# Another order of the parts on all five engines of a one-layer language-model tower

## The chip, the cores and the metric

One core of a Trainium2 chip runs the whole kernel. The metric is the device time in microseconds (us); lower is better. The core has five engines that run their own instruction streams and meet only at semaphores: TensorE (PE, matmuls and transposes), VectorE (DVE), ScalarE (ACT), GpSimd (POOL) and SyncE (SP), which here only issues DMAs. PEld is TensorE's weight load, which runs beside its matmuls.

## The reference

Tokens `x` (32 sequences of 512) are hashed with their predecessors into 262,144 buckets, the 128-wide rows are gathered and projected to 256. Then come an mLSTM block and a mixture-of-experts block, each on a normalised input and each added to its input:

```python
ids = hash_ids(token_ids, N_BUCKETS)
h = emb_weight[ids] @ proj_weight.T * scale
h = h + mlstm(layernorm(h))     # 8 heads; gates i, f with soft cap 15; recurrence over 512 steps,
                                # C = f*C + i*k v^T, n = f*n + i*k, h_t = q C / max(|q n|, exp(-m)),
                                # then a layer norm, a sigmoid output gate and Wout
h = h + ffn(layernorm(h))       # s = sigmoid(x @ enc_W + enc_b); cont = s @ s2c_W + s2c_b
                                # logits = tanh(cont @ rW1 + rb1) @ rW2 + rb2; top 2 of 8 experts
                                # relu(cont @ We1 + be1) @ We2 + be2, mixed by the gates
                                # sigmoid(o @ c2s_W + c2s_b) -> sigmoid(. @ dec_W + dec_b) -> layernorm * ln_g + ln_b
```

## The kernel before, in words

One sequence is a batch `b` (512 tokens as 4 tiles of 128). Its work is cut into named parts, and every engine has a function for its share of a part. A part's letter says at which stage it is: `g` gather, `h` head (projections, gates, q and k, decay exponents), `c` the recurrence in chunks of 64 steps, `t` output projection and norm, `f` router, `x` experts and decoder, `l` last norm and store. The stages of several batches run side by side: in one step an engine works on `g` of batch b+3, `h` of b+2, `c` of b+1, `t` and `f` of b, `x` of b-1 and `l` of b-2 (`AHEAD`).

What sets the order within a step is the table `ORDER`, written out by hand: one list of parts for each engine, gone through from first to last in every step (`run_step`). Every engine runs its instructions strictly in this order, and waits at semaphores for what others must have done. Six steps are written out at the start and five at the end, and a hardware loop (`Fori`) runs two steps per turn between them (`run_all`).

The parts of which the prediction speaks:

- Experts. TensorE `x_exp n` makes 128 hidden rows of expert chunk n (L1255, L1256) in one of two banks, Y0 and Y1, by turns; VectorE `x_exp n` (L1008) takes it from there, applies the rectifier and the gate `gb`, and writes `hid`. TensorE may start `x_exp n` only when VectorE has done `x_exp n-2`. TensorE `x_sec j` (L1267) multiplies the chunks 2j and 2j+1 of `hid` and needs VectorE's `x_exp 2j+1`.
- Recurrence. SyncE `c_gw0`, `c_gw1` (L393) fill `W` with the gate rows of chunks 0, 1 and of 2, 3 (two DMAs each, from the DRAM copy `gd`); `c_dr` (L378) loads the decay rows `decT`, from `gdec`, which `h_dw` (L370, four DMAs) has written. GpSimd `c_mask n` (L494) adds the causal mask, ScalarE `c_exp n` (L608) the exponential, VectorE `c_p n` (L847) multiplies by the scores, TensorE `c_head` (L1186) uses them. TensorE `c_us n` (L1161, L1167) makes the state updates and scores, VectorE `c_u` (L856, L859) runs the state on, GpSimd `c_bd` (L507) spreads it, GpSimd `c_qd` (L501) makes `qd` out of `decT`, and TensorE `c_int n` (L1176) uses both.
- Last norm. VectorE `l_st` (L1025 to L1033) takes the statistics, GpSimd `l_st` (L524) the root, VectorE `l_norm` (L1038) normalises `z`, GpSimd `l_gain` (L528, L530) applies gain and bias, VectorE `l_sum` (L1044) adds the residual, SyncE `l_store` (L413) stores.
- Second norm. VectorE `t_y` (L920), `t_st` (L926 to L934), GpSimd `t_st` (L519), VectorE `t_xn` (L940), TensorE `t_xnT` (L1211).
- Gates. VectorE `f_top`, `f_gate` (L959 to L993) make the gates `g`, TensorE `f_gT` (L1244) turns them, VectorE `f_gT` (L999) copies them, SyncE `f_gs` (L401) and `f_gates` (L408) send them through DRAM and back into `gb` on all partitions. VectorE `c_norm` is L906, VectorE `h_q` L784. GpSimd `g_rows` (L451) gathers, and GpSimd `h_vh` (L468 to L475) scales v.

Of the kernel before, what the change touches and what calls it, by code (L numbers as in the profile page):

```python
# [66 lines left out]
def tower(nc, A, out):  # L67
    with ExitStack() as ctx:
# [211 lines left out]
        def order(names):  # L280

            return [(n.rstrip("0123456789"), *(int(d) for d in (n[len(n.rstrip("0123456789")):],) if d)) for n in names.split()]

        ORDER = {
            "pe": order(
# [6 lines left out]
                "x_sec7 f_logit h_q x_c2s0 x_c2s1 x_c2s2 x_c2s3 f_gT h_gates x_dec0 h_carry h_k c_hoT h_back x_dec1 "  # L292
                "h_ex h_sg"),
            "dve": order(
# [3 lines left out]
                "f_gate h_fi h_q f_gT h_F c_norm h_m h_dcin h_G h_ex x_dec0 c_hoT0 x_dec1 c_hoT1"),  # L298
            "act": order(
# [3 lines left out]
            "pool": order(  # L303
                "c_mask0 l_st c_bd1 c_mask1 c_qd c_bd2 l_gain c_mask2 c_mask3 c_bd3 c_bd4 c_bd5 c_bd6 t_st c_bd7 "
                "g_rows c_norm h_st h_vh h_wv"),
            "sync": order(
                "c_gw0 c_dr c_gw1 l_store f_gs f_gates h_gd h_dw"),
        }

        def run_step(name, parts, b, u, half):  # L310
# [1031 lines left out]
```

## Time and profile before

| | us |
|---|---|
| median of 3 runs (2325.91 to 2343.37) | 2336.54 |
| the profiled execution | 2339.31 |
| its span | 2337.5 |
| TensorE busy in it | 2099.5 (90%) |
| VectorE busy | 1725.3 (74%) |
| GpSimd busy | 1046.8 (45%) |
| ScalarE busy | 956.9 (41%) |

The rows of the trace count from the start of the span. In a timeline a row gives the start, the duration, the engine, line, operation, output and inputs, how many instructions were merged, and in brackets how long the engine had been idle before it and what released it. "issue" there means that the engine waited for nothing that the profile shows. The granted clock of TensorE is a share of full speed.

### The profile page before, as it was taken

How to read it: one execution, taken by the hardware profiler on the slowest of the kernel's cores; microseconds unless marked ns; L12 is line 12 of the kernel's file. 1: busy time of each engine (PE TensorE's matmuls, PEld its weight loads, DVE VectorE, ACT ScalarE, POOL GpSimd, SP SyncE). 2: the span in 40 equal slices, each digit the busy share in tenths (PEclk: the TensorE clock that was granted, in tenths of full speed). 3: DMA queues.
4: the chain of work that ended last, by engine and by line, in shares of the span. 5: the costliest groups of instructions: out<-in, count | busy, mean ns of one | idle time of the engine just before them, and what ended most of it. 6: DMA issues, size and time to landing. Idle time of an engine off the chain costs nothing.

```text
span 2337.5 us, 46633 instructions
## 1 busy us (share of the span) xinstructions
PE 2099.5 (90%) x14243; PEld 1394.1 (60%) x14243; DVE 1725.3 (74%) x4723; ACT 956.9 (41%) x2561; POOL 1046.8 (45%) x1166
## 2 busy tenths in 40 slices
PE   3579999999999999999999999999999999999986
PEld 2456656665665666566666666566666656665553
DVE  3456777777777778778777777877787887777754
ACT  0344444443344444344444434444434444443321
POOL 2443554445454434545444545543454554344311
PEclk8579999999999999999999999999999999999998
DMA  3112222211222221122222122222112222211211
GB/s 94 33 33 69 78 76 72 74 55 38 78 78 74 69 70 60 42 79 77 75 69 66 41 65 79 76 70 75 56 43 73 79 75 68 78 53 35 73 49 52
DMA packets 66524, 151.68 MB, mean 65 GB/s; under 512 B 12136, under 2 KB 46704, under 8 KB 62064
## 3 DMA queue, kind: packets, MB, share of 16 engines
q1 hardware_dynamic: 62192, 140.23, 18.9%
q0 software_dynamic: 4096, 8.40, 1.4%
q8 instruction: 137, 2.24, 0.4%
q14 instruction: 99, 0.81, 0.1%
HBM read 122.38 MB, written 26.21 MB: 64 GB/s over the span
## 4 chain that ended last, share of the span: by engine, by line
PE 61%; DVE 16%; issue 8%; DMA 5%; SPq 4%; ACT 2%; POOL 2%; DVEq 0%; POOLq 0%; ACTq 0%
PE Y L1267 9%; PE Y L1283 6%; PE X L269 6%; PE X L271 5%; PE X L270 5%; PE X L1227 5%; PE Y L1255 5%; DMA W<-gd 4%; PE X L1186 4%; DVE z L1038 3%; PE Y L1256 3%; SPq L370 3%; PE X L1176 3%; PE X L1167 2%; PE X L1161 2%
## 5 line engine op out<-in xcount | busy, mean ns | idle before, releaser
L1008 DVE SCALAR_TENSOR_TENSOR hid<-Y,be1n,gb 128x512 f32<-128x512 f32 x512 | 367.0, 744 | 123.2 <-PE Y L1256 110.7
L608 ACT ACTIVATE W<-W,acol 128x64 f32<-128x64 f32 x1024 | 258.0, 335 | 431.3 <-POOL W L494 431.3
L1267 PE MATMUL Y<-hid,we 128*64 128x512 f32 x1024 | 290.6, 649 | 91.3 <-DVE hid L1008 91.3
L1255 PE MATMUL Y<-conth,we 128*128 128x512 f32 x512 | 251.9, 492 | 20.2 <-issue 14.7
L494 POOL TENSOR_TENSOR W<-W,future 128x512 f32<-128x512 f32 x128 | 167.5, 1320 | 156.5 <-DMA W<-gd 156.5
L1283 PE MATMUL Y<-decw,hid 128*128 128x256 f32 x1024 | 234.5, 382 | 1.5 <-ACT hid L651 1.5
L507 POOL TENSOR_TENSOR cbd<-cst,blockmask 128x264 f32<-128x264 f32 x224 | 192.2, 863 | 58.5 <-PE X L1176 29.1
L1256 PE MATMUL Y<-contl,we 128*128 128x512 f32 x512 | 212.8, 416 | 0.0
L1283 PEld LDWEIGHTS Y<-decw,hid 128*128 128x128 f32 x1024 | 189.6, 190 | 26.7 <-ACT hid L651 2.5
L1186 PEld LDWEIGHTS X<-vh,W 128*64 128x64 f32 x4096 | 161.8, 142 | 73.1 <-issue 53.8
L1255 PEld LDWEIGHTS Y<-conth,we 128*128 128x128 f32 x512 | 103.4, 202 | 141.6 <-DVE hid L1008 70.4
L1267 PEld LDWEIGHTS Y<-hid,we 128*64 128x64 f32 x1024 | 52.6, 139 | 185.7 <-DVE hid L1008 123.1
L514 POOL TENSOR_TENSOR rs<-vareps,mhalf 128x4 f32<-128x4 f32 x32 | 33.3, 1042 | 277.9 <-DVE vareps L901 277.9
L1186 PE MATMUL X<-vh,W 128*64 128x33 f32 x4096 | 155.1, 223 | 0.0
L482 POOL TENSOR_TENSOR wv<-exs,rs 128x32 f32<-128x32 f32 x32 | 10.4, 325 | 321.7 <-ACT dcol L602 321.7
L451 POOL DMA_INDIRECT e<-in_emb,idxs x128 | 128.0, 1000 | 58.4 <-issue 31.1
L1038 DVE TENSOR_SCALAR z<-z,mvf,rs 128x256 f32<-128x256 f32 x128 | 123.7, 1026 | 30.9 <-POOL rs L524 30.8
L473 POOL TENSOR_SCALAR vh<-v,rs,rsr 128x256 f32<-128x256 f32 x256 | 141.4, 565 | 7.2 <-POOL rsr L468 7.2
L632 ACT ACTIVATE sp<-X,encb 128x512 f32<-128x512 f32 x128 | 88.4, 691 | 109.1 <-PE X L271 109.1
L751 DVE COPY kg<-X 128x400 f32<-128x400 f32 x128 | 73.1, 571 | 79.0 <-PE X L271 79.0
L460 POOL TENSOR_TENSOR rs<-vareps,mhalf 128x4 f32<-128x4 f32 x32 | 32.5, 1015 | 212.5 <-DVE vareps L766 212.5
L615 ACT ACTIVATE num<-X 128x264 f32<-128x264 f32 x128 | 49.8, 389 | 185.7 <-PE X L1186 185.7
(239 smaller groups left out, 4815.8 us busy)
## 6 DMA issues: line engine op xcount, KB each, us to landing
gb<-gs SPq DMA_DIRECT2D x32, 2048.0 KB, 7.1
W<-gd SPq DMA_DIRECT2D x128, 256.0 KB, 3.9
out<-z SPq DMA_DIRECT2D x32, 512.0 KB, 3.0
gdec<-dec SPq DMA_DIRECT2D x128, 64.0 KB
decT<-gdec SPq DMA_DIRECT2D x32, 256.0 KB, 3.1
e<-in_emb,idxs POOLq DMA_INDIRECT x128
W<-in_we SPq DMA_DIRECT2D x2, 512.0 KB
gb<-in_wall SPq DMA_DIRECT2D x1, 784.0 KB
```

The costliest lines, as they stand in the source:

```text
L269: mm(dst, wh, xh, start=start, stop=False)
L473: pool.tensor_scalar(vh[:, r, c, :, 0:DV], v[:, c, :].rearrange("p (h d) -> p h d", d=DV), rs[:, u, c:c + 1], rsr[:, r, c:c + 1], ALU.mult ...
L494: pool.tensor_tensor(r, r, bc1(future[:], (P, NH, L)), ALU.add).then_inc(masked.sem, 1)
L507: pool.tensor_tensor(cbd[:, slot(s)].rearrange("p (g n) -> p g n", n=HW), bc1(cst[:, s - 1], (P, 2, HW)), blockmask[:].rearrange("p h d -> ...
L608: ins = act.activation(W[:, c, h * L:(h + 1) * L], W[:, c, h * L:(h + 1) * L], ACT.Exp, bias=acol[:, c, h:h + 1], scale=-1.0)
L1008: dve.scalar_tensor_tensor(out=hid[:, ch % 4, :], in0=Y[ch % 2][:], scalar=be1n[:, ch:ch + 1], in1=gb[:, ch // 2, :], op0=ALU.max, op1=ALU ...
L1038: ins = dve.tensor_scalar(z[:, c, :], z[:, c, :], mvf[:, c, 0:1], rs4[:, c:c + 1], ALU.subtract, ALU.mult)
L1186: ins = mm(X[2][r * L:(r + 1) * L, h * DV1:(h + 1) * DV1], W[:, c, h * L:(h + 1) * L], vh[:, r, c, h, :], start=False, stop=h == NH - 1)
L1255: mm(Y[ch % 2][:], w, conth[:], start=True, stop=False)
L1256: mm(Y[ch % 2][:], w, contl[:], start=False, stop=True).then_inc(w1_t.sem, 1)
L1267: mm(Y[2][x:x + M, :], we2[:, ch, :], hid[:, ch % 4, :], start=ch == 1, stop=j == NCH // 2 - 1).then_inc(w2_t.sem, 1)
L1283: ins = mm(Y[j][:, c * D:(c + 1) * D], hid[:, k, t:t + P], decw[:, k, :], start=k == 0, stop=k == 3)
```

## The change

Only the table `ORDER` changes; every function, tile, semaphore and DMA stays as it is. All five lists are written in another order. The lines of SyncE and GpSimd in full, TensorE's and VectorE's cut to their beginning (up to `x_exp10` and `l_sum`):

```diff
             "pe": order(
-                "x_exp0 x_exp1 t_y0 x_exp2 x_exp3 c_us0 x_sec0 x_exp4 x_exp5 t_y1 x_exp6 x_sec1 x_sec2 x_exp7 x_exp8 "
-                "c_us1 x_exp9 x_exp10 c_int0 c_head0 c_head1 c_head2 c_head3 c_head4 c_head5 x_sec3 c_head6 c_head7 "
+                "x_exp0 x_exp1 t_y0 x_exp2 x_exp3 c_us0 x_sec0 x_sec1 t_y1 x_exp4 x_exp5 c_us1 x_exp6 x_exp7 c_int0 "
+                "c_head0 c_head1 x_sec2 x_exp8 x_exp9 c_us2 c_head2 x_sec3 x_exp10 x_exp11 c_us3 c_head3 c_head4 "
...
             "dve": order(
-                "x_exp0 x_exp1 l_st c_u0 c_u1 x_exp2 x_exp3 x_exp4 l_norm x_exp5 x_exp6 c_p0 x_exp7 x_exp8 c_u2 c_p1 "
-                "c_u3 l_sum x_exp9 x_exp10 t_y0 t_y1 c_u4 c_p2 c_u5 t_st c_u6 x_exp11 t_xn c_p3 x_exp12 t_xnT0 t_xnT1 "
+                "x_exp0 x_exp1 l_st x_exp2 x_exp3 c_u0 l_norm c_u1 c_p0 x_exp4 x_exp5 x_exp6 c_u2 c_u3 x_exp7 c_p1 "
+                "x_exp8 x_exp9 c_u4 c_u5 c_p2 x_exp10 l_sum x_exp11 t_y0 t_y1 c_u6 t_st c_p3 t_xn x_exp12 x_exp13 "
...
             "pool": order(
-                "c_mask0 l_st c_bd1 c_mask1 c_qd c_bd2 l_gain c_mask2 c_mask3 c_bd3 c_bd4 c_bd5 c_bd6 t_st c_bd7 "
-                "g_rows c_norm h_st h_vh h_wv"),
+                "l_st c_mask0 c_mask1 c_bd1 c_qd c_mask2 l_gain c_bd2 c_bd3 c_bd4 c_bd5 c_mask3 c_bd6 c_bd7 t_st h_st "
+                "c_norm g_rows h_vh h_wv"),
             "sync": order(
-                "c_gw0 c_dr c_gw1 l_store f_gs f_gates h_gd h_dw"),
+                "c_gw0 c_gw1 c_dr l_store f_gs f_gates h_gd h_dw"),
```

Further on, VectorE's `c_norm` moves from behind `h_F` to ahead of `h_q` and `f_gT`; its `c_den` moves from ahead of `h_proj0` to behind `h_proj1`; ScalarE's `h_dec` moves ahead of `c_hoT1`; and on TensorE `h_k` stands ahead of `h_carry`, while `c_int3`, `c_head24` to `c_head31` and `h_eT` move ahead of `t_xnT`.

TensorE in the loop, behind the second product (`x_sec0`) of a step. `Y0`, `Y1` are the two banks of the expert chunks. First before:

```order
L1203 MATMUL X4<-woutT,hoT 128x256 x4
L1255 MATMUL Y0<-conth,we1 128x512
L1256 MATMUL Y0<-contl,we1 128x512
L1267 MATMUL Y2<-hid,we2 64x512 x4
L1255 MATMUL Y1<-conth,we1 128x512
L1256 MATMUL Y1<-contl,we1 128x512
L1255 MATMUL Y0<-conth,we1 128x512
L1256 MATMUL Y0<-contl,we1 128x512
L1161 MATMUL X01<-wv,kg 64x132 x4
L1167 MATMUL X01<-qbd,kT 64x256 x4
```

and in the change:

```order
L1203 MATMUL X4<-woutT,hoT 128x256 x4
L1255 MATMUL Y0<-conth,we1 128x512
L1256 MATMUL Y0<-contl,we1 128x512
L1255 MATMUL Y1<-conth,we1 128x512
L1256 MATMUL Y1<-contl,we1 128x512
L1161 MATMUL X01<-wv,kg 64x132 x4
L1167 MATMUL X01<-qbd,kT 64x256 x4
L1255 MATMUL Y0<-conth,we1 128x512
L1256 MATMUL Y0<-contl,we1 128x512
L1255 MATMUL Y1<-conth,we1 128x512
L1256 MATMUL Y1<-contl,we1 128x512
L1176 MATMUL X2<-cbd,qd 64x264 x2
```

Before, four products L1267 (`x_sec1` and `x_sec2`, chunks 2 to 5) stand together behind chunk 6. Now `x_sec1` is ahead of these rows, `x_sec2` behind them, and `c_int0` (L1176) comes directly behind chunk 7, where before it came behind chunk 10.

VectorE in the loop, from the end of `l_st` on. First before:

```order
L1033 TENSOR_SCALAR vareps4<-mvf 128x4
L856 COPY cst<-X01 128x132
L859 SCALAR_TENSOR_TENSOR cst<-cst,dcol,X01 128x132
L1008 SCALAR_TENSOR_TENSOR hid<-Y0,be1n,gb 128x512
L1008 SCALAR_TENSOR_TENSOR hid<-Y1,be1n,gb 128x512
L1008 SCALAR_TENSOR_TENSOR hid<-Y0,be1n,gb 128x512
L1038 TENSOR_SCALAR z<-z,mvf,rs4 128x256 x4
L1008 SCALAR_TENSOR_TENSOR hid<-Y1,be1n,gb 128x512
L1008 SCALAR_TENSOR_TENSOR hid<-Y0,be1n,gb 128x512
L847 TENSOR_TENSOR W<-X01,W 128x512
```

and in the change:

```order
L1033 TENSOR_SCALAR vareps4<-mvf 128x4
L1008 SCALAR_TENSOR_TENSOR hid<-Y0,be1n,gb 128x512
L1008 SCALAR_TENSOR_TENSOR hid<-Y1,be1n,gb 128x512
L856 COPY cst<-X01 128x132
L1038 TENSOR_SCALAR z<-z,mvf,rs4 128x256 x4
L859 SCALAR_TENSOR_TENSOR cst<-cst,dcol,X01 128x132
L847 TENSOR_TENSOR W<-X01,W 128x512
L1008 SCALAR_TENSOR_TENSOR hid<-Y0,be1n,gb 128x512
L1008 SCALAR_TENSOR_TENSOR hid<-Y1,be1n,gb 128x512
L1008 SCALAR_TENSOR_TENSOR hid<-Y0,be1n,gb 128x512
```

The normalisation L1038 now stands ahead of chunk 4 (the third L1008 from here) instead of behind it, and `c_p0` (L847), which stood behind chunk 6, also comes ahead of chunk 4.

## Rows read from the trace of the kernel before

**Rows 1.** The page, part 1: busy time of each engine.

```profile
PE 2099.5 (90%) x14243; PEld 1394.1 (60%) x14243; DVE 1725.3 (74%) x4723; ACT 956.9 (41%) x2561; POOL 1046.8 (45%) x1166
```

**Rows 2.** Waits over the whole span: engine, line, releaser; us, times, longest.

```profile
PE Y L1267 <- DVE hid L1008: 91.3, 42, 4.3
PE X L1244 <- DVE g L993: 18.0, 30, 2.4
```

**Rows 3.** Timeline of TensorE: first and last loop step, and one stall.

```profile
236.62 0.60 PE L1244 MATMUL X<-ident,g 128*8 128x128 f32 x4 [0.21 <-DVE g L993]
...
1220.38 1.08 PE L1267 MATMUL Y<-hid,we 128*64 128x512 f32 x4
1224.77 1.97 PE L1267 MATMUL Y<-hid,we 128*64 128x512 f32 x4 [3.32 <-DVE hid L1008]
...
2158.38 0.60 PE L1244 MATMUL X<-ident,g 128*8 128x128 f32 x4 [0.37 <-DVE g L993]
```

**Rows 4.** Two steps in windows: length; busy PE, PEld, DVE, ACT, POOL; granted clock; DMA.

```profile
1144.05:1172.89 28.84, 25.90 (x238) 15.23 (x239) 25.07 (x52) 9.62 (x37) 20.75 (x19) 1.00 0.26 72
1172.89:1210.50 37.61, 36.92 (x207) 27.00 (x205) 28.64 (x95) 18.67 (x42) 10.59 (x17) 1.00 0.17 64
1210.50:1241.20 30.70, 27.38 (x242) 15.72 (x240) 24.82 (x53) 11.16 (x39) 21.90 (x21) 0.94 0.26 70
1241.20:1280.25 39.05, 37.18 (x206) 27.09 (x206) 28.94 (x95) 20.16 (x45) 12.08 (x19) 1.00 0.19 65
```

**Rows 5.** Timeline of TensorE, from t_xnT on.

```profile
1173.86 0.67 PE L1176 MATMUL X<-cbd,qd 128*64 128x264 f32 x4
...
1175.77 0.47 PE L1255 MATMUL Y<-conth,we 128*128 128x512 f32 x1
```

**Rows 6.** Timeline of VectorE in the step from 1210.50, and one row of the end.

```profile
1211.41 1.41 DVE L1008 SCALAR_TENSOR_TENSOR hid<-Y,be1n,gb 128x512 f32<-128x512 f32 x2 [0.77 <-PE Y L1256]
...
1219.91 4.15 DVE L1038 TENSOR_SCALAR z<-z,mvf,rs 128x256 f32<-128x256 f32 x4 [1.31 <-POOL rs L524]
1223.98 1.40 DVE L1008 SCALAR_TENSOR_TENSOR hid<-Y,be1n,gb 128x512 f32<-128x512 f32 x2
1225.30 0.68 DVE L847 TENSOR_TENSOR W<-X,W 128x512 f32<-128x512 f32 x1
...
2238.18 1.37 DVE L1038 TENSOR_SCALAR z<-z,mvf,rs 128x256 f32<-128x256 f32 x4
```

**Rows 7.** Timeline of GpSimd in the same step.

```profile
1217.62 1.28 POOL L494 TENSOR_TENSOR W<-W,future 128x512 f32<-128x512 f32 x1 [4.53 <-DMA W<-gd]
1218.86 1.02 POOL L524 TENSOR_TENSOR rs<-vareps,mhalf 128x4 f32<-128x4 f32 x1
...
1221.84 1.31 POOL L501 TENSOR_TENSOR qd<-qT,decT 128x512 f32<-128x512 f32 x1
...
1224.14 2.36 POOL L528 TENSOR_TENSOR z<-z,lng 128x1024 f32<-128x1024 f32 x1 [0.23 <-DVE z L1038]
1226.57 2.38 POOL L530 TENSOR_TENSOR z<-z,lnb 128x1024 f32<-128x1024 f32 x1
```

**Rows 8.** Timeline of SyncE's queue: issues of the DMAs.

```profile
1202.77 0.34 SPq L408 DMA_DIRECT2D gb<-gs  x1
...
1209.18 3.13 SPq L370 DMA_DIRECT2D gdec<-dec  x4
1212.68 1.13 SPq L393 DMA_DIRECT2D W<-gd  x2
1214.85 0.34 SPq L378 DMA_DIRECT2D decT<-gdec  x1
```

**Rows 9.** DMA issues of the whole span: count, KB each, median us to landing.

```profile
gb<-gs SPq DMA_DIRECT2D x32, 2048.0 KB, 7.1
W<-gd SPq DMA_DIRECT2D x128, 256.0 KB, 3.9
...
decT<-gdec SPq DMA_DIRECT2D x32, 256.0 KB, 3.1
```

**Rows 10.** Timeline of ScalarE: the exponential of one chunk.

```profile
1151.75 2.02 ACT L608 ACTIVATE W<-W,acol 128x64 f32<-128x64 f32 x8 [7.15 <-POOL W L494]
```

More of the change, by code:

```diff
@@ L285, in tower @@
             "pe": order(
[6 rows of a table removed]
-                "x_sec7 f_logit h_q x_c2s0 x_c2s1 x_c2s2 x_c2s3 f_gT h_gates x_dec0 h_carry h_k c_hoT h_back x_dec1 "
-                "h_ex h_sg"),
[6 rows of a table added]
+                "f_route x_sec7 f_logit h_q x_c2s0 x_c2s1 x_c2s2 x_c2s3 f_gT h_gates x_dec0 h_k h_carry c_hoT h_back "
+                "x_dec1 h_ex h_sg"),
             "dve": order(
[3 rows of a table removed]
-                "f_gate h_fi h_q f_gT h_F c_norm h_m h_dcin h_G h_ex x_dec0 c_hoT0 x_dec1 c_hoT1"),
[3 rows of a table added]
+                "f_gate h_fi c_norm h_q f_gT h_F h_m h_dcin x_dec0 h_G h_ex c_hoT0 c_hoT1 x_dec1"),
             "act": order(
[3 rows of a table removed]
[3 rows of a table added]
             "pool": order(
-                "c_mask0 l_st c_bd1 c_mask1 c_qd c_bd2 l_gain c_mask2 c_mask3 c_bd3 c_bd4 c_bd5 c_bd6 t_st c_bd7 "
-                "g_rows c_norm h_st h_vh h_wv"),
+                "l_st c_mask0 c_mask1 c_bd1 c_qd c_mask2 l_gain c_bd2 c_bd3 c_bd4 c_bd5 c_mask3 c_bd6 c_bd7 t_st h_st "
+                "c_norm g_rows h_vh h_wv"),
             "sync": order(
-                "c_gw0 c_dr c_gw1 l_store f_gs f_gates h_gd h_dw"),
+                "c_gw0 c_gw1 c_dr l_store f_gs f_gates h_gd h_dw"),
         }
```

16 rows, old and new, of the table ORDER are left out of this document.

## The prediction

> **What bounds the kernel now.** I began with the busy shares [rows 1]: TensorE is busy 90% of the span, VectorE 74%. So TensorE sets the end, and an order can only win what TensorE waits, and lose by new waits. The sum of waits names them [rows 2]: 91.3 us in 42 waits of the second expert product L1267 for VectorE's `hid`, and 18.0 us of the gate transpose L1244 for `g`. The timeline shows where the first lies [rows 3]: at 1220.38 `x_sec1` runs, and `x_sec2` directly behind it starts only at 1224.77, after 3.32 us. It needs chunk 5 from VectorE. The loop's first and last `f_gT` lie 28 steps apart, so a step takes (2158.38 - 236.62) / 28 = 68.6 us, and about 3 us of it is this one wait.
>
> Why chunk 5 is late is in two timelines. VectorE runs its strict list, and chunk 5 stands behind `l_norm`, which ran from 1219.91 to 1224.06 after a wait of 1.31 us for GpSimd's root, and chunk 5 follows at 1223.98 [rows 6]. The root L524 ran only at 1218.86, since GpSimd's list has `c_mask0` ahead of it, and this waited 4.53 us for the gate rows `W` to land [rows 7]. So a DMA holds up a norm that has nothing to do with it. And `l_norm` is dear: four instructions take 4.15 us beside a busy GpSimd, and 1.37 us at 2238.18, where GpSimd has no recurrence left to do [rows 6].
>
> I cut a step in two legs, from `x_exp0` to `t_xnT` on TensorE and from there to the next `x_exp0` [rows 4]. The first leg took 28.84 and 30.70 us, with TensorE busy 25.90 and 27.38 of it. The same work took 1.5 us longer in the second, where the granted clock was 0.94 instead of 1.00, behind the longer wait. The row at 1224.77 shows it: four products take 1.97 instead of 1.08 us [rows 3]. The second leg took 37.61 and 39.05 us and is nearly all TensorE work; the 1.4 us between them are the loop's turn, once in two steps.
>
> **The change, part by part.** Only orders move, so no work is added or removed; the terms are waits.
>
> *First leg, TensorE.* `c_int3`, eight heads and `h_eT` move in: 1175.77 - 1173.86 = 1.9 us [rows 5]. Its work is then 25.9 + 1.9 = 27.8 us at full clock.
>
> *First leg, VectorE.* The leg ends when `t_xn` is done. VectorE starts 0.9 us after TensorE (1211.41 against 1210.50) [rows 6]. Its work in the leg was 25.07 and 24.82 us [rows 4]; the same parts stay in it, and the rest of `c_p3` comes in, 0.4. Its own waits: chunks 6, 8 and 10 each find TensorE's result 0.2 to 0.5 us late, because TensorE may begin chunk n only when VectorE is done with n-2, and the result comes 0.9 after the start: 1.1 together. The two statistics cost 0.3 in gaps between their instructions. `t_xn` waits for GpSimd's root, which takes 1.02 like the one for `l_norm` [rows 7], against 0.6 of `c_p3` beside it: 0.5 with the hand-off. Sum 0.9 + 25.0 + 0.4 + 1.1 + 0.3 + 0.5 = 28.2, and 0.1 for TensorE to see it: **28.3 us**. That is above TensorE's 27.8, so VectorE sets this leg, and of TensorE's own waits (0.7 before chunks 6 and 7, a little at `t_xnT`) nothing is added.
>
> This holds if `l_norm` and `c_p0` are on time. GpSimd's root now comes first: statistics done 4.4 after the start, root done 5.5, and VectorE, with chunks 2 and 3 and one copy, arrives at 5.95. The wait of 1.31 is gone. I take `l_norm` at 4.15, since the mask additions start at about the same time, so it ends at 10.1. `c_p0` needs `c_mask0` and `c_exp0`. `c_mask0` started 7.1 us into the step (1217.62) [rows 7], when the `W` loads issued at 1212.68 had landed [rows 8]. Two moves act on that. `h_dec` stands ahead of the second `c_hoT` on ScalarE, so the four `gdec` writes start about 1.2 us earlier. `c_norm` stands ahead of `f_gT` on VectorE; its four instructions are of the shape that takes 1.37 us undisturbed [rows 6], so `gT` and the gates' broadcast `gb` go 1.3 us later. `gb`, issued at 1202.77, takes 7.1 us [rows 8, 9]; now it lands at about 1211.2, 0.7 into the step, and the first chunk needs it at 0.9. The small `gd` write lands behind it, and `W` is issued at 1211.4 instead of 1212.68. So `c_mask0` starts at 6.0, the exponential (2.02) [rows 10] ends at 6.0 + 1.28 + 2.02 + 0.1 = 9.4, and VectorE comes to `c_p0` at 10.4. Room: 1.0 us.
>
> *The decay rows.* Before, `decT` was issued behind the first two `W` loads, at 1214.85 [rows 8], and `qd` was ready at 1223.15 [rows 7], long before `c_int0`. Now it is last, and `c_int0` is earlier: TensorE reached 1220.38, 9.9 into the step, with chunks 0 to 6; `x_sec1` (1.0), `c_us1` (0.8) and chunk 7 (0.5) more give 12.2, and with its wait at chunks 6 and 7 it comes at 12.9. `c_gw1` is issued when `c_gw0` has landed, at 6.1 to 7.2, and lands 3.9 later [rows 9], at 11.1. `decT` is issued at 7.4; alone it would land at 7.4 + 3.1 = 10.5, behind the `W` rows at 11.4, and if none of its transfer overlaps theirs at 11.1 + 3.1 = 14.2. With 1.31 for the multiplication [rows 7] `qd` is ready at 11.8, 12.7 or 15.5. I take 12.7, because the first `W` loads and the `decT` behind them overlapped in the same way, and cost it at nothing: the chunk 6 wait covers it. At the far end it costs 2.6.
>
> The Trainium skill (DMA: Bandwidth & Descriptors, Queues, rings and completion order) says that each DMA engine takes the descriptors of one ring in the order of issue. That speaks against putting `decT` last; by it alone `decT` waits for both `W` loads, and the sum would stand between 12.7 and the late end.
>
> *Second leg.* It gives away the 1.9 us: (37.61 + 39.05) / 2 - 1.9 = **36.4 us** [rows 4, 5]. The tight places: VectorE does `c_den` after `h_proj1`, so `c_hm` and chunk 15 end just before `f_s2c`, where it had 2 us to spare; `c_norm` delays `h_F` by 1.3, which `h_k` ahead of `h_carry` covers (0.8) together with `x_dec0`. `g_rows` and `h_vh` go later on GpSimd: `h_vh` would end 3 us before `h_wv`. The router's chain on VectorE then has gathers beside it instead of `h_vh`; this could take away the 0.6 us wait for `g` (18.0 in 30) [rows 2] or leave it, and I leave it.
>
> *Sum.* 28.3 + 36.4 = 64.7 us. Six hand-offs above have less than 0.3 us of room; I add 0.4 for them, an estimate. 65.1 against 68.6 is 3.5 us a step, and 28 x 3.5 = 98. Start and end have no such wait worth counting and keep their times. The profiled span 2337.5 becomes 2239; with the 1.8 around the span (2339.31 - 2337.5), **2241 us**. The median shown is 2336.54, 2.8 under the profiled execution; I do not shift for that.
>
> **The rivals.**
>
> *A, the forecast*: VectorE sets the first leg, 65.1 a step, 2241 us. Chance 0.55; its own range, with 0 to 1.2 for the tight places and a `qd` up to 1 us late, is 2215 to 2275.
>
> *B, the wait moves to `c_int0`*: `qd` is 1 to 2.6 us late, and with it `x_sec2`, chunks 8 and 9 behind it on TensorE, and `c_mask2` and `l_gain` on GpSimd, for which `l_sum` on VectorE waits. For it: one queue, and 512 KB ahead of `decT`. Against: the overlap named above. At the far end 67.3 a step: 2339.3 - 28 x 1.3 = 2303; its middle is 2280. Chance 0.17.
>
> *C, GpSimd lets go*: `l_norm` starts while GpSimd waits for `W`, and takes 1.37 instead of 4.15. Of the 2.8 only 1.0 counts, since `c_p0` is not ready before 9.4. With the wait for `g` gone too (0.6), 63.5 a step: 2339.3 - 28 x 5.1 = 2196. Chance 0.12. The Trainium skill (SBUF — State Buffer, Who interferes with whom) has a rule for this: one pair of ports is shared, and whichever of VectorE's two-port instruction and GpSimd's starts first holds it to its end. By that rule the order of starting decides, and here `l_norm` at 5.95 meets `c_mask0` at 6.0.
>
> *D, slower*: `W` lands late. VectorE now has chunks 4, 5 and 6 behind `c_p0`, and `c_p0` behind `W`, mask and exponential; before, only chunk 7 on stood behind it. Every microsecond beyond the 1.0 of room is then one of the step. The gain is used up when `c_mask0` starts 4.5 us later, at 10.5; at 11.5, 2339 + 28 = 2367 us. What could do it is the broadcast of `gb`, later by 1.3, with gathers of `g_rows` now in its stretch. Against: `W` is still issued earlier than before. Chance 0.06.
>
> *E, no difference*: the lists do what they say, but the hand-offs cost 3 us instead of 0.4; 2316 to 2360. Chance 0.10.
>
> **How the numbers follow.** About 1% (23 us) is what a measurement of this kernel can tell from no change. Faster by more: A, B and C, 0.84. Within: E, 0.09. Slower: D and the bad end of E, 0.07. The range 2205 to 2300 holds A, nearly all of B and a part of C, and leaves 0.2 out.
>
> **What would show it.** In the profile after: the waits of L1267 for `hid` fall from 91.3 to below 25 us; `l_norm` is no longer released by L524; `x_exp0` to `t_xnT` takes 28 to 29 us in every step; the clock is 1.00 in both legs. B would show as waits of L1176 for `qd`, C as L1038 near 0.35 us each, D as waits of L847 for ScalarE. The forecast is wrong if a wait of over 1 us stands in each step at L1176, L1211, or L1255 behind chunk 5.

## The result and the profile after

| | before | after |
|---|---|---|
| median, us | 2336.1 (4 runs, 2325.91 to 2343.37) | 2236.89 (4 runs, 2235.41 to 2240.06) |
| ratio | | 0.958 (95%: 0.954 to 0.962) |
| profiled execution | 2339.31 | 2240.06 |
| its span | 2337.5 | 2238.2 |

The forecast was 2241 us, with a range of 2205 to 2300. The page's part 1 of the changed kernel, and its row of the granted clock:

```profile
span 2238.2 us, 46633 instructions
PE 2069.5 (92%) x14243; PEld 1386.4 (62%) x14243; DVE 1677.6 (75%) x4723; ACT 961.8 (43%) x2561; POOL 1043.8 (47%) x1166
PEclk8678999999999999999999999999999999999998
```

The span is 99.3 us shorter. TensorE's busy time is 30.0 us shorter with the same 14243 matmuls [rows 1], at a mean granted clock of 0.962 against 0.953, and 69 us are idle time that is gone. TensorE's waits, over the whole span (us in total, times, longest):

```profile
PE Y L1255 <- issue: 30.0, 12, 3.7
PE X L1161 <- DVE W L847: 8.6, 8, 3.7
PE X L1161 <- issue: 7.3, 12, 2.5
PE X L1176 <- issue: 6.5, 14, 1.6
PE X L1244 <- DVE g L993: 2.7, 2, 2.1
PE Y L1267 <- DVE hid L1008: 2.3, 2, 1.2
```

The large wait of before, 91.3 us of L1267 for `hid` [rows 2], is down to 2.3, and L1244's wait for `g` from 18.0 to 2.7. A row that I had not forecast is now the largest: 30.0 us of "issue" before L1255, 12 times. In the timeline it is always `x_exp0` behind a turn of the loop, where the program goes back to the loop's start: 12 times for 13 turns. Before, the same twelve had 14.7 us.

Two steps as windows (length; busy PE, PEld, DVE, ACT, POOL; granted clock; DMA share, GB/s), cut at `x_exp0` and `t_xnT` as in [rows 4]:

```profile
1098.75:1128.02 29.27, 29.17 (x279) 17.75 (x279) 24.80 (x53) 9.36 (x36) 18.47 (x17) 0.94 0.23 66
1128.02:1163.18 35.16, 34.95 (x165) 25.32 (x166) 27.37 (x94) 18.87 (x41) 11.57 (x18) 1.00 0.19 70
1163.18:1192.09 28.91, 27.68 (x281) 16.62 (x280) 23.76 (x53) 11.17 (x40) 21.44 (x19) 1.00 0.26 73
1192.09:1229.67 37.58, 34.95 (x168) 25.45 (x166) 27.55 (x94) 20.59 (x45) 13.56 (x20) 1.00 0.21 71
```

Third row, a first leg: TensorE is busy 27.68 of 28.91 us, where it was 25.90 of 28.84 before [rows 4]: the heads that moved in fill what was a wait. The fourth row is 2.4 us longer than the second at the same busy time, since it ends in a turn; the first has the clock at 0.94, since it starts behind one. Over 28 steps in a row (the 26 of the loop and one written out on either side; the prediction calls them the loop's own) the means are 28.70 for the first leg, 36.20 for the second and 64.90 for a step; before, they were 30.44, 38.19 and 68.63.

The first leg from 1163.18 on. VectorE (start, duration, engine, line, operation, output and inputs, idle time before and its releaser):

```profile
1167.58 1.41 DVE L1008 SCALAR_TENSOR_TENSOR hid<-Y,be1n,gb 128x512 f32<-128x512 f32 x2
1169.11 2.35 DVE L1038 TENSOR_SCALAR z<-z,mvf,rs 128x256 f32<-128x256 f32 x4
1173.49 0.69 DVE L847 TENSOR_TENSOR W<-X,W 128x512 f32<-128x512 f32 x1 [1.77 <-ACT W L608]
```

GpSimd:

```profile
1167.63 1.04 POOL L524 TENSOR_TENSOR rs<-vareps,mhalf 128x4 f32<-128x4 f32 x1 [1.91 <-DVE vareps L1033]
1170.04 2.55 POOL L494 TENSOR_TENSOR W<-W,future 128x512 f32<-128x512 f32 x2 [1.36 <-DMA W<-gd]
1175.22 1.29 POOL L501 TENSOR_TENSOR qd<-qT,decT 128x512 f32<-128x512 f32 x1 [1.92 <-DMA decT<-gdec]
```

TensorE:

```profile
1174.28 0.46 PE L1161 MATMUL X<-wv,kg 64*64 64x132 f32 x8 [0.74 <-issue]
1176.61 0.67 PE L1176 MATMUL X<-cbd,qd 128*64 128x264 f32 x4 [0.30 <-issue]
```

The root now runs as soon as the statistics are there and `l_norm` has no wait, where it had 1.31 us for L524 [rows 6]. `l_norm` takes 2.35 us here instead of 4.15, and had started 0.93 us ahead of `c_mask0`; few steps are so quick, and the mean of all is 3.1. What TensorE still waits in this leg follows the DMAs: `c_p0` (L847) ends at 1174.18, 1.77 us late by ScalarE and the `W` loads before it, and `c_us1` starts at 1174.28; `qd` ends at 1176.51, 1.92 us late by `decT`, and `c_int0` starts at 1176.61. The trace calls both "issue", but the starts stand 0.1 us behind these ends.

### The profile page after: what moved, and what is told of

Same layout as the page of the kernel before. It is cut to its first block, busy times and chain, and to the rows that moved or that the text cites. A ratio compares the mean times of both kernels' runs of the same rounds, so it can differ in the third digit from the quotient of the medians.

```text
span 2238.2 us, 46633 instructions
## 1 busy us (share of the span) xinstructions
PE 2069.5 (92%) x14243; PEld 1386.4 (62%) x14243; DVE 1677.6 (75%) x4723; ACT 961.8 (43%) x2561; POOL 1043.8 (47%) x1166
## 4 chain that ended last, share of the span: by engine, by line
PE 74%; issue 7%; DVE 5%; POOL 4%; DMA 4%; ACT 3%; SPq 2%; POOLq 0%; DVEq 0%; ACTq 0%
PE Y L1283 9%; PE Y L1267 8%; PE X L269 6%; PE X L271 6%; PE X L270 6%; PE Y L1255 5%; PE X L1227 5%; PE Y L1256 4%; PE X L1186 4%; PE X L1203 4%; PE X L1176 3%; ACT hid L651 2%; PE X L1167 2%; PE X L1161 2%; POOL cbd L507 1%
## 5 line engine op out<-in xcount | busy, mean ns | idle before, releaser
L1008 DVE SCALAR_TENSOR_TENSOR hid<-Y,be1n,gb 128x512 f32<-128x512 f32 x512 | 368.5, 747 | 136.3 <-PE Y L1256 129.8
L1267 PE MATMUL Y<-hid,we 128*64 128x512 f32 x1024 | 269.1, 613 | 2.3 <-DVE hid L1008 2.3
L1255 PE MATMUL Y<-conth,we 128*128 128x512 f32 x512 | 238.9, 467 | 34.1 <-issue 30.0
L1256 PE MATMUL Y<-contl,we 128*128 128x512 f32 x512 | 206.5, 403 | 0.0
L507 POOL TENSOR_TENSOR cbd<-cst,blockmask 128x264 f32<-128x264 f32 x224 | 182.9, 837 | 36.5 <-PE X L1176 26.4
L1186 PEld LDWEIGHTS X<-vh,W 128*64 128x64 f32 x4096 | 153.5, 143 | 47.7 <-issue 28.5
L1255 PEld LDWEIGHTS Y<-conth,we 128*128 128x128 f32 x512 | 99.0, 193 | 126.1 <-issue 71.8
L494 POOL TENSOR_TENSOR W<-W,future 128x512 f32<-128x512 f32 x128 | 164.9, 1298 | 20.9 <-DMA W<-gd 20.9
L451 POOL DMA_INDIRECT e<-in_emb,idxs x128 | 133.5, 1043 | 58.4 <-issue 31.1
L1203 PE MATMUL X<-woutT,hoT 128*128 128x256 f32 x512 | 138.2, 417 | 0.0
L1203 PEld LDWEIGHTS X<-woutT,hoT 128*128 128x128 f32 x512 | 104.8, 210 | 42.8 <-issue 25.5
L524 POOL TENSOR_TENSOR rs<-vareps,mhalf 128x4 f32<-128x4 f32 x32 | 33.3, 1041 | 185.0 <-DVE vareps L1033 185.0
L847 DVE TENSOR_TENSOR W<-X,W 128x512 f32<-128x512 f32 x128 | 87.7, 685 | 41.9 <-ACT W L608 41.6
```

Of the source, the lines that this page charges most:

```text
L494: pool.tensor_tensor(r, r, bc1(future[:], (P, NH, L)), ALU.add).then_inc(masked.sem, 1)
L507: pool.tensor_tensor(cbd[:, slot(s)].rearrange("p (g n) -> p g n", n=HW), bc1(cst[:, s - 1], (P, 2, HW)), blockmask[:].rearrange("p h d -> ...
L1008: dve.scalar_tensor_tensor(out=hid[:, ch % 4, :], in0=Y[ch % 2][:], scalar=be1n[:, ch:ch + 1], in1=gb[:, ch // 2, :], op0=ALU.max, op1=ALU ...
L1186: ins = mm(X[2][r * L:(r + 1) * L, h * DV1:(h + 1) * DV1], W[:, c, h * L:(h + 1) * L], vh[:, r, c, h, :], start=False, stop=h == NH - 1)
L1203: ins = mm(X[3 + j][:, c * D:(c + 1) * D], hoT[:, k, (2 * j + c) * P:(2 * j + c + 1) * P], woutT[:, k, :], start=k == 0, stop=k == 1)
L1255: mm(Y[ch % 2][:], w, conth[:], start=True, stop=False)
```

## The experiments

The kernel before ran beside each. Its medians were 2338.44, 2336.83 and 2339.15 us in the three groups that ran together (e2, e3, e4, e7; e0, e5, e6, e9; e1, e8, e10, e11), so kernels of different groups are compared by their ratios. Steps and legs are means over the same 28 steps, read from the timeline of TensorE.

**The changed kernel once more.**

> The changed kernel once more, as the measure for the small differences in this group: 2237 us, ratio 0.957.

Measured 2241.52 us, ratio 0.958 (0.956 to 0.960). Step 64.98 us.

### Where the gain came from

**e1, the root alone.** The kernel before with

```diff
-"c_mask0 l_st c_bd1 c_mask1 ...
+"l_st c_mask0 c_bd1 c_mask1 ...
```

> The kernel before with one swap: GpSimd runs the norm's root (l_st) ahead of the first mask addition c_mask0, instead of behind it. Theory (the wait of a norm for a DMA is the start of the chain): VectorE's l_norm loses its 1.31 us wait for the root, chunk 5 is done 1.3 us earlier, and TensorE's wait at x_sec2 (3.3 us a step, 91.3 in all) falls to about 2.0, 55 in all; 28 x 1.3 = 36, time 2300 (2290 to 2312). Rival 1, it is the place of l_norm ahead of chunk 5 with its 4.15 us and not the root: under 12 us gained, 2325 or more, L1267's waits still over 80. Rival 2, the root was all: L1267 under 25 us, 2265 or less.

Measured 2272.72 us, ratio 0.972 (0.970 to 0.974): 66 us from swapping two words, where the whole change brought 99, and under the 2290 to 2312 of the theory. Its waits (PE), and `l_norm` in its timeline:

```profile
PE Y L1267 <- DVE hid L1008: 54.4, 44, 2.5
PE X L1244 <- DVE g L993: 18.8, 30, 2.6
PE Y L1255 <- issue: 13.1, 12, 1.3
1178.77 4.43 DVE L1038 TENSOR_SCALAR z<-z,mvf,rs 128x256 f32<-128x256 f32 x4
```

The waits of L1267 fell by 36.9 us, to 54.4, as the theory had it (55). But the time fell by nearly twice as much. The second half is TensorE's busy time, 2066.2 us against 2099.5, at a mean clock of 0.974 against 0.953. My 36 us counted the wait and forgot the slow products behind it, though I had read both in [rows 3].

What the other 33 us of the change come from was not taken apart: neither the heads that moved between the legs nor the new places of the chunks were tried alone.

**e8, chunk 5 ahead of the norm.** The kernel before with

```diff
-"... x_exp4 l_norm x_exp5 x_exp6 c_p0 ...
+"... x_exp4 x_exp5 l_norm x_exp6 c_p0 ...
```

> The kernel before with one swap: VectorE runs chunk 5 of the experts (x_exp5) ahead of l_norm instead of behind it; GpSimd's root still waits behind c_mask0. Theory: chunk 5 is ready when x_sec1 ends, so the 3.3 us wait at x_sec2 is gone, L1267's waits fall under 20 us; some of it comes back, because chunk 6 now stands behind l_norm and TensorE needs its buffer back for chunk 8, about 1 us; 28 x 2.3 = 64, time 2275 (2255 to 2295). Rival 1: the wait only moves to L1255 or x_sec3 behind chunk 6, time over 2315. Rival 2: nothing comes back, 2250 or less, and the rest of the change has brought little beyond this one swap.

Measured 2299.43 us, ratio 0.983 (0.982 to 0.985), between theory and rival 1. The wait of L1267 is down to 4.7 us, and another took its place:

```profile
PE Y L1255 <- DVE hid L1008: 75.9, 56, 2.9
```

The timeline shows how, VectorE first, then TensorE:

```profile
1197.84 4.17 DVE L1038 TENSOR_SCALAR z<-z,mvf,rs 128x256 f32<-128x256 f32 x4 [0.69 <-POOL rs L524]
1201.92 0.74 DVE L1008 SCALAR_TENSOR_TENSOR hid<-Y,be1n,gb 128x512 f32<-128x512 f32 x1
1202.72 0.50 PE L1255 MATMUL Y<-conth,we 128*128 128x512 f32 x1 [1.84 <-DVE hid L1008]
```

Now chunk 6 stands behind `l_norm`, and TensorE waits for its bank at L1255. Behind which chunk the norm stands is worth 40 us; when it can start is worth more.

**e6, half a norm.** The changed kernel with `l_norm` on two of its four tiles (the other two stay unnormalised, so this output is not the reference's):

```diff
-for c in range(NT):
+for c in range(NT // 2):
     ins = dve.tensor_scalar(z[:, c, :], z[:, c, :], mvf...
```

> The changed kernel, but l_norm normalises two of its four tiles only (the other two stay as they are). My prediction said that VectorE sets the first leg of a step: then 1.6 us less work of VectorE there (L1038 takes 3.3 us for four) makes each step 1.5 us shorter, 28 x 1.5 = 42, so 2195. Rival, TensorE sets the leg: in the trace after it is busy 29.17 of 29.27 us in one first leg. Then nothing changes beyond 5 us: 2232 to 2237.

Measured 2238.58 us, ratio 0.956 (0.954 to 0.958), step 64.90: no difference from the changed kernel. VectorE's groups (busy us, mean ns, idle before), first e6:

```profile
L1038 DVE TENSOR_SCALAR z<-z,mvf,rs 128x256 f32<-128x256 f32 x64 | 51.5, 844 | 1.1 <-POOL rs L524 1.1
L847 DVE TENSOR_TENSOR W<-X,W 128x512 f32<-128x512 f32 x128 | 87.8, 686 | 75.5 <-ACT W L608 73.7 <-issue 1.8
```

then the changed kernel:

```profile
L1038 DVE TENSOR_SCALAR z<-z,mvf,rs 128x256 f32<-128x256 f32 x128 | 100.2, 844 | 1.1 <-POOL rs L524 1.1
L847 DVE TENSOR_TENSOR W<-X,W 128x512 f32<-128x512 f32 x128 | 87.7, 685 | 41.9 <-ACT W L608 41.6
```

VectorE had 48.7 us less to do, and 32.1 of it went straight into longer waits of L847 for ScalarE's `W`. By itself this shows that VectorE's work ahead of `c_p0` is not the limit; the edit does not touch the work behind it. That this does not set the leg either stands in TensorE's rows: in the 16 first legs that are not behind a turn it is busy 27.67 us and idle 0.80 of 28.48 on average (27.66 and 0.78 in e6), nearly all at `c_us1` and `c_int0`. So TensorE's own 27.7 us set the leg, with 0.8 us of hand-offs.

**e2, the DMA order.** The changed kernel with SyncE's list as before:

```diff
-"c_gw0 c_gw1 c_dr l_store ...
+"c_gw0 c_dr c_gw1 l_store ...
```

> The changed kernel with SyncE's list alone put back (c_gw0 c_dr c_gw1). My theory: the queue's order is not what the gain comes from. The decay rows land some 3 us earlier, GpSimd's wait for decT (47.1 us over the span after the change) goes, but TensorE's first c_int is limited by TensorE's own list; the second W loads come one DMA later and c_mask2 follows c_qd anyway. Expected 2237, within 5 us of the changed kernel. Rival: with the W loads last again, the masks and exponentials of chunks 2 and 3 are late and with them l_gain and l_sum: 0.5 to 1 us a step, 2250 to 2265. Other rival: decT last costs something today, then faster, about 2225.

Measured 2230.79 us, ratio 0.954 (0.952 to 0.957), between the theory and the second rival. The wait of `qd` for `decT` (47.1 us in the changed kernel) and that of L1176 are gone from its lists. TensorE's waits at L1161 grew ("issue" 7.3 to 12.7, for `W` 8.6 to 12.5), and so did the masks' for `W`, from 20.9 us:

```profile
POOL W L494 <- DMA W<-gd: 28.9, 32, 4.3
```

In the 16 steps that are not behind a turn its first leg is 27.91 us instead of 28.48. So `decT` at the end brought nothing and by this trace costs 0.57 us in such a step; 16 x 0.57 = 9 us, against 6 and 11 us between the medians. The intervals of this ratio and of e0's just overlap, so the gain is likely and not shown, and in e10 it is not there.

**e5, the gathers early again.** The changed kernel with, in GpSimd's list,

```diff
-c_bd7 t_st h_st c_norm g_rows h_vh h_wv
+c_bd7 t_st g_rows h_st c_norm h_vh h_wv
```

> The changed kernel with GpSimd's g_rows put back to its old place behind t_st, so that h_vh again runs beside VectorE's f_top and f_gate. After the change L977, L990 and L993 take 0.19 us each, before 0.5, and TensorE's wait for g (L1244) fell from 18.0 to 2.7 us. Theory: h_vh beside them is the cause; the wait comes back, 0.55 us a step, 28 x 0.55 = 15 us, 2252. Rival: the chain is early enough for another reason (ScalarE's f_top ahead of x_c2s0): no wait, 2237.

Measured 2254.35 us, ratio 0.965 (0.963 to 0.967). Its groups and waits, and behind them the group L977 of the changed kernel:

```profile
L977 DVE TENSOR_TENSOR eq<-iota,ixf 128x32 f32<-128x32 f32 x32 | 12.2, 383 | 1.1
PE Y L1255 <- issue: 35.5, 12, 3.4
PE X L1161 <- DVE W L847: 15.9, 16, 6.4
L977 DVE TENSOR_TENSOR eq<-iota,ixf 128x32 f32<-128x32 f32 x32 | 6.5, 203 | 1.1
```

Slower by 13 us against e0 and 17 against the changed kernel, but not by the wait for `g`. The first of VectorE's router instructions, L977, gets slower again beside `h_vh` (383 ns against 203; before the change 481), L990 and L993 hardly (216 and 272 ns; before, 440 and 476), and the wait of L1244 for `g` is only 3.8 us, where it was 18.0. The overlap of before came back only in part, so whether `h_vh` made that wait is not shown. What grew is TensorE's idle time at `x_exp0` behind the turns, 5.5 us, at L1161 for `W`, 7.3 us, and its busy time, 7.5 us.

### The loop's turn

The largest idle time that is left is TensorE's at `x_exp0` behind a turn. TensorE in the changed kernel, behind a turn and without one:

```profile
1098.75 0.76 PE L1255 MATMUL Y<-conth,we 128*128 128x512 f32 x1 [2.01 <-issue]
1100.60 2.62 PE L1203 MATMUL X<-woutT,hoT 128*128 128x256 f32 x8
1163.18 0.48 PE L1255 MATMUL Y<-conth,we 128*128 128x512 f32 x1
1164.19 1.89 PE L1203 MATMUL X<-woutT,hoT 128*128 128x256 f32 x8
```

and in the kernel before, behind a turn:

```profile
1144.05 0.47 PE L1255 MATMUL Y<-conth,we 128*128 128x512 f32 x1 [1.24 <-issue]
1145.06 1.89 PE L1203 MATMUL X<-woutT,hoT 128*128 128x256 f32 x8
```

The wait was 1.0 to 1.5 us before, mean 1.2, and is 1.9 to 3.7 us now, mean 2.5. Behind it L1203 took over 2.4 us in 10 of 12 turns, and in one of 12 before. The windows of 4.15 us behind these two turns, after and before:

```profile
1098.75:1102.90 4.15, 4.15 (x13) 3.39 (x13) 2.73 (x6) 0.00 (x0) 0.28 (x1) 0.60 0.51 140
1144.05:1148.20 4.15, 4.15 (x28) 3.31 (x32) 3.06 (x10) 0.55 (x2) 1.10 (x1) 1.00 0.57 150
```

The granted clock is 0.60, a mean of stretches at 1.2 and at 2.4 GHz, and TensorE gets through 13 instructions instead of 28; ahead of the wait, from 1090.00 to 1096.70, it was 1.00.

**e4, no loop.** The changed kernel with all 37 steps written out (line numbers fall by 5):

```diff
-for b in range(-3, 3): ...
-with eng.Fori(0, (NB - 6) // 2) as i: ...
-for b in range(NB - 3, NB + 2): ...
+for b in range(-3, NB + 2):
+    run_step(name, parts, b, b % 2, b // 2)
```

> The changed kernel with all 37 steps written out, no hardware loop; the order of the work is the same. After the change a step that ends in a turn of the loop has a second leg 2.5 us longer than the others, and the first leg behind it is 0.7 us longer. Theory: the turn costs 3.2 us, 13 of them 40 us: 2197 and no waits of L1255 for 'issue'. Rival: the fetch of instructions stalls behind the gates' broadcast wherever it comes, loop or not: gaps named issue of 1 to 3 us elsewhere, 2230 to 2240.

Measured **2186.76 us**, ratio 0.936 (0.934 to 0.939). Two of its legs:

```profile
1071.48:1099.65 28.17, 27.69 (x282) 16.62 (x280) 25.07 (x53) 11.03 (x40) 21.27 (x18) 1.00 0.27 75
1099.65:1134.54 34.89, 34.69 (x167) 25.43 (x166) 27.40 (x94) 18.92 (x42) 11.43 (x18) 1.00 0.19 71
```

No gap at `x_exp0`, clock 1.00, 63.10 us a step. The 13 turns had cost 50 us, 3.9 each, where 40 was expected. By the legs, the 12 ways back to the loop's start had cost 3.6 us each (37.67 against 34.92 in the second leg that ends there, 29.00 against 28.16 in the first leg behind it), 43 us; the rest is 0.3 us in each of the other first legs and 0.15 in each of the other second ones.

**e11, the kernel before without its loop**, by the same edit.

> The kernel before with all 37 steps written out instead of 13 turns of a loop of two. In the changed kernel writing them out took about 50 us (2237 to 2187), 3.9 per turn: 2.5 of idle time at x_exp0 and a lower clock behind it. Theory, the turn costs as much here: 2336 - 50 = 2286 (2275 to 2297), and the order's gain without turns is the same 4.2%. Rival, the turn costs here only the 1.2 us of idle time that the trace shows at x_exp0 and what the second leg was longer by (1.4): 13 x 1.4 = 18, time 2318 (2308 to 2325); then the change made the turn dearer, by some 30 us, and without it the order gains 130 us, not 99.

Measured 2318.47 us, ratio 0.992 (0.990 to 0.993): only 20.7 us, so the rival holds, and the change made the turns dearer by about 30. Without turns on either side the order gains 2318.47 - 2186.76 = 132 us. Why a turn was cheap before stands in the waits at `x_sec2`, behind a turn and one step later (the second is in [rows 3]); it is followed by the same wait in e11:

```profile
1157.52 1.08 PE L1267 MATMUL Y<-hid,we 128*64 128x512 f32 x4 [2.49 <-DVE hid L1008]
1143.17 1.08 PE L1262 MATMUL Y<-hid,we 128*64 128x512 f32 x4 [3.12 <-DVE hid L1003]
```

In the kernel before this wait was on average 2.26 us in the 12 steps behind a turn and 3.59 in the 14 others. Behind a turn TensorE started its step later, while the mask loads and the norm ran on: `l_norm` began 8.56 us behind `x_exp0` there and 9.66 elsewhere. So a part of the turn, 12 x 1.33 = 16 us, was paid out of that wait, and with the wait gone it is paid in full. By this estimate, which leaves the slow products out, it is about half of the 30 us; the waits at `x_exp0` themselves, 30.0 us against 14.7, make the other half.

**What makes the wait at the turn longer now.** It is not the shorter wait at `x_sec2`: in e1 and e8, where that wait is shorter or nearly gone, the twelve waits at the turn stayed at 13.1 and 12.9 us. Three possible causes were tried in the changed kernel.

**e3**, the gates' broadcast earlier: `c_norm` behind `h_F` again on VectorE, so that `gb` is issued 1.1 to 1.3 us earlier.

```diff
-"f_gate h_fi c_norm h_q f_gT h_F h_m ...
+"f_gate h_fi h_q f_gT h_F c_norm h_m ...
```

> The changed kernel with VectorE's c_norm put back behind h_F, so that gT and the broadcast of the gates go about 1.3 us earlier. In both traces TensorE's x_exp0 behind a turn of the loop starts 2.0 to 2.5 us after the broadcast gb has landed (10 of 12 turns). Theory: the fetch of instructions at the turn stands behind the broadcast. Then the gap at the turn falls from 2.5 to about 1.3 us, 12 x 1.2 = 14 us, and a part of the slow clock behind it: 2215 to 2225. Rival: the gap belongs to the turn and to how early TensorE comes there, not to the broadcast: no change, 2237, gaps 2.5. It may also get slower, if c_hoT then waits for c_norm: 2245.

**e7**, fewer bytes: from the second sequence on the broadcast goes to 64 of the 128 partitions (the others keep old gates, so this output is not the reference's; line numbers rise by 1).

```diff
-sp_.dma_start(gb[:], gs...broadcast_to((P, E, S)))
+rows = P if isinstance(b, int) and b == 0 else P // 2
+sp_.dma_start(gb[0:rows], gs...broadcast_to((rows, E, S)))
```

> The changed kernel, but from the second sequence on the gates are broadcast to 64 of the 128 partitions only (half the bytes; the other half keeps old gates). Theory of the fetch behind the broadcast: it lands 2 to 3 us earlier, and the gap at the turn closes to its floor, under 1 us: 12 x 2 = 24 us and some clock, 2205 to 2215. The W loads, which stand behind it, may also start earlier. Rival, the gap belongs to the turn alone: gaps stay at 2.5 us, 2230 to 2237.

**e9**, the last semaphores before the turn earlier: ScalarE's `h_dc` ahead of `h_qbd2`, VectorE's `h_G h_ex` ahead of `x_dec0`.

> The changed kernel with TensorE's last waits of a step met earlier: ScalarE's h_dc ahead of its second h_qbd, VectorE's h_G and h_ex ahead of x_dec0. The broadcast is not what holds the turn: with c_norm back or half the bytes the gap stayed at 2.4 and 2.3 us. New theory: behind a turn of the loop TensorE's first matmul comes 4.0 to 4.9 us after the last semaphore for which TensorE had to wait in the step before it (dc_ok, made by h_dc; 4.4 to 4.9 in before, where h_dc ends 3.5 us ahead of TensorE's last transposes; 4.0 to 4.5 in most turns of the change, where it ends 2.0 us ahead of them). Here the last wait is met about 1.2 us earlier: gaps of 1.3 instead of 2.5 us, 12 x 1.2 = 14 us and a part of the slow clock behind them, 2215 to 2222. Rival: the gap is TensorE's own turn, counted from its last instruction: gaps stay 2.5, 2235 to 2240.

Their waits, in this order:

```profile
PE Y L1255 <- issue: 28.7, 12, 3.1
PE Y L1256 <- issue: 27.8, 12, 3.0
PE Y L1255 <- issue: 28.6, 12, 2.8
```

All three stay at 2.3 to 2.4 us each. Times: 2231.87 (0.956, 0.953 to 0.959), 2230.69 (0.955, 0.952 to 0.957) and 2232.32 (0.955, 0.953 to 0.957), by the ratios 4 to 8 us under e0, with intervals that overlap. In e3 the first product came 3.6 us behind the landing of `gb` on average instead of 2.5, later by about as much as that landed earlier; in e7 the landing itself hardly moved (7.1 us behind the issue, as in the changed kernel), so that one tests the bytes alone. Neither an earlier broadcast nor an earlier last semaphore shortens the wait here.

A candidate that these three leave out stands in the page's part 3, which lists DMA packets of a kind named "instruction". Queue 8 in the changed kernel, then in e4:

```profile
q8 instruction: 137, 2.24, 0.4%
q8 instruction: 114, 1.87, 0.3%
```

The kernel before has 137 packets too, and e11 114. In all 11 traces with the loop (the kernel before, the changed one and nine runs), at each of the 12 waits at `x_exp0`, one such packet of 16 KB starts 2.6 to 3.1 us ahead of `x_exp0` and has landed 1.6 to 1.9 us ahead of it; no such packet stands ahead of the `x_exp0` of the steps between. So the wait goes by when this load starts: on average 1.53 us ahead of the end of TensorE's work before, and 0.21 ahead of it now, which is the 1.3 us by which the mean wait grew. In e5, where the load starts 0.31 us behind the end of TensorE's work, the mean wait is 2.96 us. No run moved the load alone, so that it holds TensorE up is argued from these times and not shown, and why it starts later against TensorE's work is open.

### The best version

**e10**: no loop, SyncE's list as in e2 and the parts as in e9.

> The changed kernel with three edits: all 37 steps written out (alone 2187), the SyncE list as before with the decay rows behind the first weight load (alone 2231, 6 to 10 us less than the changed kernel), and ScalarE's h_dc and VectorE's h_G, h_ex earlier at the end of a step (alone 2232). If the three add up: 2187 - 6 - 5 = 2176 (2170 to 2182). Rival: the last two only helped at the loop's turn, and without turns they bring nothing: 2184 to 2190.

Measured 2186.08 us, ratio 0.934 (0.933 to 0.936): the same as e4, so the rival holds. Its first leg is 0.24 us shorter than e4's (27.92 against 28.16), its second 0.18 longer (35.12 against 34.94). Whatever e2 and e9 bring with a loop, they don't bring without it.

## Why the prediction was right, and where it was not

The time, 2236.89 against 2241, the range and the main mechanism came out. Some of the terms did not, and they made up for one another: that the time came within 5 us is luck. Point by point:

- **The chain at `x_sec2`** (mask load, root, norm, chunk 5, TensorE): shown by e1 and e8. L1267's waits fell to 2.3 us, under the 25 named, and those of `l_norm` for L524 from 30.8 to 1.1.
- **"VectorE sets this leg", 28.3 us: this step failed, though its number was near** (28.70), which is luck. e6 took half of `l_norm` away and nothing changed. TensorE's own work was forecast at 27.8 and measured 27.68; the rest are its hand-offs, which I left out as covered, and the legs behind a turn. And the leg was not 28 to 29 us in every step, as named, but 27.2 to 30.1, inside in 17 of 28. The sum for VectorE was too high because `l_norm`, taken at 4.15, took 3.1 in the mean (100.2 / 32), so of rival C a part came true.
- **The port.** The rule that the prediction drew from the Trainium skill (SBUF — State Buffer, Who interferes with whom), that the order of starting decides between VectorE's two-port instructions and GpSimd's, agrees with this step: `l_norm` started at 1169.11, 0.93 us ahead of `c_mask0`, and took 2.35 us; in e1 it started at 1178.77, 0.31 behind `c_mask0` at 1178.46, and took 4.43. These two are near the ends of their ranges. In 27 steps of the changed kernel the norm took 2.3 us where it started 0.8 to 0.9 us ahead (4 steps), 3.3 to 3.8 where 0.1 to 0.5 ahead (10), and 2.8 to 4.4 where behind (13); its mean in e1 is 3.7 (118.5 / 32). Each of its four instructions meets GpSimd anew, so an early start saves the first ones only.
- **`W` and `decT`.** `c_mask0` was forecast 6.0 us into the step and started at 6.86 in the one shown, the latest of the 16 that are not behind a turn (mean 6.31); the room of 1.0 us for `c_p0` was used up, L847 waits 41.6 us in all for ScalarE where it was 12.4, and TensorE lost 0.74 us at `c_us1`, 0.38 on average. `qd` was forecast ready at 12.7 and was at 13.33 (mean 12.91), 0.1 before `c_int0` started. I costed both at nothing. This is the mild end of rivals B and D; e2 puts `decT` at 0.57 us in a step without a turn. The ring rule of the Trainium skill (DMA: Bandwidth & Descriptors, Queues, rings and completion order) put `qd` between 12.7 and the late end of 15.5 us; the trace agrees with 13.33. It stayed 2.2 us ahead of the late end. `decT` took 3.7 us from issue to landing in the median, 3.1 before [rows 9]; but it took 4.0 in e2 with the order of before, so the longer time is not shown to come from its place.
- **The second leg**, forecast 36.4, was 36.20, by two errors that cancel. Without a turn at its end it is 35.09 (before, 37.57), about 1.9 + 0.6 less: the 1.9 us of moved work as forecast, and the 0.6 us wait for `g`, which I left in and which went (15.3 us in all). With one it is 37.67.
- **"The loop's turn, 1.4 us", taken over unchanged: mis-sized.** It costs 3.9 us a turn now (e4), 50 in all, and cost 1.6 before (e11), 20.7 in all.
- **The clock.** "1.00 in both legs" holds in the first legs that are not behind a turn; behind one it was 0.90 to 0.95 in ten of 12. I had tied the clock's fall to the wait at `x_sec2` and gave no cost to the one at `x_exp0`.
- **The sum.** 28 x (68.63 - 64.90) = 104 us in the steps, where 98 was forecast; the span fell by 99.3, so the time ahead of and behind these 28 steps grew by 5: the first of them starts about 6 us later than before.

No rival came out as a whole. The condition that I named for a wrong forecast, over 1 us in each step at L1176, L1211 or behind chunk 5, was not met. The one that came near to mattering was not named: a wait only in every second step.

## What to carry to other kernels

When a strict order makes an engine wait, look up the chain for an instruction whose place ties unrelated work together: here a root behind a mask that waits for a DMA, worth 66 us in two words. Before you sum up a gain, ask which costs are today paid out of the wait that you remove; the turn of the loop was in part hidden in it, and together with its own longer wait it took back 30 of 132 us. And test a claim of who sets a stretch by halving that engine's work, and look where the saved time goes: a sum that fits the measured time does not show it. Read means beside the one step that you show: the step shown here had the latest mask and one of the quickest norms.

## What the runs showed of the hardware

- The way back to the start of a loop that runs on all engines leaves TensorE idle for 0.8 to 3.7 us, called "issue" in the trace. The same order of parts written out has none of it, and costs nothing elsewhere that these runs show (2186.76 against 2236.89 us). In all 132 cases of 11 traces the first product starts 1.6 to 1.9 us behind the landing of a 16 KB packet of the instruction queue; what sets when this load starts stays open.
- TensorE's idle time can cost twice. Behind idle times of 1.9 to 3.7 us at the turn the same eight matmuls of L1203 took 2.4 us or more in 10 of 12 cases instead of 1.89, behind 1.0 to 1.5 us in one of 12. The length is not all that counts: the two that stayed quick stand behind 2.42 and 2.10 us. In e1 36.9 us less waiting at L1267 came with 33.3 us less busy time. But in e11 the four products behind waits of 2.7 to 4.0 us at `x_sec2` took 1.08 us, their quick time, in 15 of 26 steps.
- One `l_norm` instruction of VectorE (128x256, f32) took 0.40 us alone and mostly 0.83 or 1.36 us beside GpSimd's additions. In the changed kernel and e4 the first of the four took 0.40 us in all 30 steps in which it started 0.09 us or more ahead of `c_mask0`, and 1.3 to 1.5 us in the 12 in which it started between 0.07 us ahead of it and 0.12 us behind.
